# Three PSUM banks for the up products, two for the down sums

**Profile.** The page is one execution under the profiler, slowest core; times in us unless marked ns, Lnnn a source line. Parts: engine busy times, 40 slices in busy tenths (PEclk is TensorE's granted clock), DMA queues, the critical chain, the costliest instruction groups (busy, mean ns, idle before and its releaser), DMA issues.

```text
span 208.1 us, 3848 instructions
## 1 busy us (share of the span) xinstructions
PE 194.4 (93%) x1445; PEld 161.9 (78%) x1445; DVE 132.2 (64%) x424; ACT 91.7 (44%) x154; POOL 52.2 (25%) x60
## 2 busy tenths in 40 slices
PE   7989999978999999999998999998999998997992
PEld 5746554333699999999998899998899998875561
DVE  2699766577897979747561643752571672487794
ACT  2265783773343433352386234277234339404201
POOL 4226897005980104340000020130020111011120
PEclk9999999999999999999999999999999999999997
DMA  6997023100000000000000000000000000000000
GB/s 171 379 384 309 2 54 106 46 0 3 0 0 5 0 0 6 0 3 0 0 3 0 0 3 0 0 5 0 25 3 2 3 0 0 25 0 3 2 25 25
DMA packets 4988, 8.27 MB, mean 40 GB/s; under 512 B 413, under 2 KB 3178, under 8 KB 4714
## 3 DMA queue, kind: packets, MB, share of 16 engines
q1 hardware_dynamic: 4394, 7.33, 9.8%
q10 hardware_dynamic: 576, 0.71, 1.2%
HBM read 7.51 MB, written 0.52 MB: 39 GB/s over the span
## 4 chain that ended last, share of the span: by engine, by line
PE 61%; DVE 7%; ACT 4%; issue 3%; DVEq 0%; ACTq 0%
PE PS L1243 24%; PE PS L1228 7%; PE PS L1229 7%; PE PS L1232 7%; PE PS L1283 2%; PE PS L1254 2%; DVE PTs L781 2%; PE PS L1275 2%; ACT L419 1%; PE PS L990 1%; PE PS L1290 1%; ACT Pn L419 1%; PE PS L1320 1%; PE PS L1082 1%; ACT H L400 1%
## 5 line engine op out<-in xcount | busy, mean ns | idle before, releaser
L400 ACT ACTIVATE H<-PS 128x512 f32<-128x512 f32 x64 | 38.1, 596 | 69.2 <-PE PS L1232 68.9
L1243 PE MATMUL PS<-W2s,H 128*128 128x128 f32 x512 | 68.1, 277 | 0.0
L1243 PEld LDWEIGHTS PS<-W2s,H 128*128 128x128 f32 x512 | 62.6, 191 | 1.7 <-ACT H L400 0.8
L1228 PE MATMUL PS<-Zhi,W1hi 128*128 128x256 f32 x128 | 41.2, 322 | 2.1 <-ACT H L400 2.1
L1232 PE MATMUL PS<-Zlo,W1hi 128*128 128x256 f32 x128 | 36.1, 282 | 0.0
L1229 PE MATMUL PS<-Zhi,W1lo 128*128 128x256 f32 x128 | 36.0, 281 | 0.0
L236 POOL TENSOR_TENSOR rstd<-ve,mhalf 128x2 f32<-128x2 f32 x12 | 8.4, 700 | 95.3 <-DVE ve L501 95.3
L752 DVE SCALAR_TENSOR_TENSOR X<-PS,gate,X 128x128 f32<-128x128 f32 x64 | 19.4, 344 | 14.0 <-PE PS L1243 13.8
L1228 PEld LDWEIGHTS PS<-Zhi,W1hi 128*128 128x128 f32 x128 | 24.4, 191 | 3.5 <-ACT H L400 2.6
L1229 PEld LDWEIGHTS PS<-Zhi,W1lo 128*128 128x128 f32 x128 | 24.4, 190 | 0.0
L1232 PEld LDWEIGHTS PS<-Zlo,W1hi 128*128 128x128 f32 x128 | 24.1, 188 | 0.0
(11 more groups left out here) (179 smaller groups left out, 308.0 us busy)
## 6 DMA issues: line engine op xcount, KB each, us to landing
Wst<-up SPq DMA_DIRECT2D x8, 256.0 KB, 5.3
W2s<-down SPq DMA_DIRECT2D x2, 1024.0 KB, 11.4
C1s<-c SPq DMA_DIRECT2D x1, 749.0 KB, 7.6
W1s<-w SPq DMA_DIRECT2D x1, 583.0 KB, 8.8
X<-x SPq DMA_DIRECT2D x2, 256.0 KB, 4.9
out<-X SPq DMA_DIRECT2D x4, 128.0 KB, 1.8
C0s<-c ACTq DMA_DIRECT2D x1, 356.0 KB, 6.4
ctx<-ctx SPq DMA_DIRECT2D x1, 308.0 KB, 6.5
```

What stands on the lines that cost most here:

```text
L400: nc.scalar.activation(H[:, u % NH, :], PS[:, u % 2, :], ACT.Silu).then_inc(silu_ok, 1)
L1228: nc.tensor.matmul(to, hi, Zhi[:, columns_of(q)], start=(i == 0), stop=False)
L1243: last = nc.tensor.matmul(PS[:, 2 + n % NY, t * P:(t + 1) * P], H[:, u % NH, i * SQ + t * P:i * SQ + (t + 1) * P], W2s[:, e, 2 * pair + i, :],
```

**Timings so far.**

| what | before |
|---|---|
| time, median of 3 runs | 209.7 us (209.67 to 209.93) |
| profiled execution, its own time | 209.84 us |
| span of the profile | 208.1 us |
| TensorE matmuls busy | 194.4 us (93%) |
| VectorE busy | 132.2 us (64%) |
| ScalarE busy | 91.7 us (44%) |
| 512 down matmuls (L1243) | 68.1 us, 277 ns each |
| 64 SiLU (L400) | 38.1 us, 596 ns each |
| 64 gated sums (L752) | 19.4 us, 344 ns each |

**Reference program.**

```python
logits = einsum('btd,ed->bte', x, Wr)       # then softmax, the two best, gate
h = silu(einsum('btd,efd->btef', x, W1))    # up: 128 -> 512, each of 8 experts
y = einsum('btef,edf->bted', h, W2)         # down: 512 -> 128
out = einsum('bte,bted->btd', gate, y)      # gated sum, added to x
```

**Patch.** The sums of down products take turns over banks 2 and 3 alone, and bank 4, so freed, becomes the third bank of the up products. The wait of an up product for SiLU, and that of a down product for `y_used`, follow the number of banks.

```diff
 LAG = 4
 NH = 6
 NST = 4
-NY = 3
+NY = 2
+UPS = (0, 1, 4)
...
-                nc.scalar.activation(H[:, u % NH, :], PS[:, u % 2, :], ACT.Silu).then_inc(silu_ok, 1)
+                nc.scalar.activation(H[:, u % NH, :], PS[:, UPS[u % 3], :], ACT.Silu).then_inc(silu_ok, 1)
...
-                if u >= 2:
-                    pe.wait_ge(silu_ok, u - 1)
+                if u >= 3:
+                    pe.wait_ge(silu_ok, u - 2)
...
-                    to = PS[:, u % 2, i * SQ:(i + 1) * SQ]
+                    to = PS[:, UPS[u % 3], i * SQ:(i + 1) * SQ]
```

**Predicted.** The prediction took TensorE to bound the kernel where the change acts; 209.7 + 5.3 (waits for gated sums) - 2.1 (SiLU waits) = 212.9 us. It forecast 212.8 us, 8 times in 10 between 211.3 and 214.3.

**Effect.** The edit cost 1.6% of the run time.

The changed kernel takes 215.25 us (median of 4, 211.85 to 216.03) against 209.69 us before (209.67 to 209.93). The ratio is 1.0163, 95% interval 1.0121 to 1.0206; it leaves out the executions of 215.80 and 216.03 us (over 1.5% above the fastest, as is 218.59 us further down), which is why it is smaller than 215.25 / 209.69 = 1.0265. The profiled execution took 214.69 us, with a span of 212.9 us (before: 208.1).

What follows compares the result with a forecast made beforehand.

Steps and rivals of the forecast that it cites:

- The direction: Whole kernel: the change makes it slower, chance 0.92, against 0.05 for faster and 0.03 for within 0.2%.
- the waits: First down products of experts 2, 3, 4 and 6 wait on TensorE for VectorE's early gated sums, adding 5.3 us.
- shifts of 2.5, 3.0, 4.7 and 5.3 us: TensorE's accumulated delay after the first down products of experts 2, 3, 4 and 6; nothing behind absorbs it.
- VectorE's third gated sum would be late: Gated sum 2 moves from 72.60 to about 75.5 us, as VectorE's Zlo hangs on an up product behind expert 3's down.
- The SiLU waits: Up products' three waits for SiLU on TensorE, none above 0.9 us, vanish; 2.1 us come back whole.
- a restart: Weight load restarting behind expert 2's wait on TensorE: makes a wait of 2.3 us cost about 2.5.
- The way to the other side: VectorE's first gated sums early enough that the two banks are never awaited: 207.6 us, only 2.1 us of SiLU waits counting.

**Why the prediction was right, and which of its terms were off.**

The direction was right and so were the waits; the time, 215.25 us against 212.8 predicted, lies 2.4 us higher and above the range of 211.3 to 214.3, because the prediction had no term for TensorE's clock. The measured ratio, 1.0163 or 213.1 us, is close to the forecast, but that is luck in part: it rests on an execution of 214.69 us, in which the clock fell, and one of 211.85 us, in which it held. Where the clock held, the times (211.85, 212.25 and 213.29 us) lie in the range; where it fell (214.69 to 216.03 us), above it.

**Main cause.** The change makes TensorE wait for VectorE's first gated sums, which come late. With the sums over two banks alone, and the up products left on two, the kernel took 214.9 to 218.6 us beside 209.96; the whole change, run beside it, took 212.3 to 215.1. With both halves of the change put off until the first eight sums and twenty up products were through, it took 207.13 us. So the cost lies in the first quarter of the tokens, and there alone; the third up bank is a gain in both places where it was tried. The cost has two parts: 5.3 us of waiting, and, in executions where TensorE's clock fell behind the waits, 2.6 us of slower matmuls.

**The waits: right, step by step.** The prediction let the first down products of experts 2, 3, 4 and 6 wait, with shifts of 2.5, 3.0, 4.7 and 5.3 us after each. The kernel with its waits filled by useless matmuls, where the clock held, shows these shifts undisturbed. Its down products of unit 3 start 0.55 us earlier than before (61.87 for 62.42), so 0.55 is added: the first down products of experts 2, 3, 4 and 6 start at 65.93, 69.88, 75.25 and 83.48 us for 64.03, 67.46, 71.04 and 78.69 before, which is 2.45, 2.97, 4.76 and 5.34 us. That VectorE's third gated sum would be late because it hangs, over ScalarE, on a stalled TensorE, was right too. In the changed kernel's own profile the wait of expert 3 doesn't show: TensorE came there at half clock, and so late that the sum was already read. The rows before, of unit 3 and of experts 2 and 6:

```profile
62.42 1.06 PE L1243 MATMUL PS<-W2s,H 128*128 128x128 f32 x8
...
64.03 1.06 PE L1243 MATMUL PS<-W2s,H 128*128 128x128 f32 x8
...
78.69 1.06 PE L1243 MATMUL PS<-W2s,H 128*128 128x128 f32 x8
```

**The SiLU waits: right in kind, too small by 0.7 us.** The prediction took the idle time that the profile shows, 2.1 us, and allowed a restart only behind the new waits. But here, too, the interrupted stream of matmuls lost more than its idle time. Before, in the first of these waits, an up product started 1.95 us behind the start of the down product ahead of it (107.93 to 109.88), and 0.81 us is usual (106.33 to 107.14): 1.14 us lost for 0.89 us of idle:

```profile
106.33 1.05 PE L1243 MATMUL PS<-W2s,H 128*128 128x128 f32 x8
107.14 0.36 PE L1228 MATMUL PS<-Zhi,W1hi 128*128 128x256 f32 x1
...
107.93 1.06 PE L1243 MATMUL PS<-W2s,H 128*128 128x128 f32 x8
109.88 0.39 PE L1228 MATMUL PS<-Zhi,W1hi 128*128 128x256 f32 x1 [0.89 <-ACT H L400]
```

Over all three it shows in the distance of later matmuls. The transposes of the second attention's weights, one set in each of the three later quarters, came 6.51, 5.68 and 4.84 us later than before in the changed kernel, and TensorE's piece ahead of the first of these waits (two transposes at 90.38 us before, 98.05 now) 7.67 us later. So 7.67 - 4.84 = 2.83 us came back. The first and the last of these, before and then after:

```profile
90.38 0.38 PE L990 MATMUL PS<-C0s,X 128*128 128x128 f32 x2
...
176.26 1.04 PE L1275 MATMUL PS<-C0s,Pn 128*77 128x128 f32 x8
```

```profile
98.05 0.38 PE L991 MATMUL PS<-C0s,X 128*128 128x128 f32 x2
...
181.10 1.03 PE L1276 MATMUL PS<-C0s,Pn 128*77 128x128 f32 x8
```

**The clock: the step that was missed.** The prediction kept every matmul at its length of before. Behind the waits of 2.29 and 1.56 us the granted clock fell to its lower level, 0.50 of full speed in steps of half a microsecond (1.2 for 2.4 GHz), and eight down matmuls took 1.91 us for 1.06. With the waits filled, the profiled execution had a clock of 1.00 there and a span of 210.1 us instead of 212.9. Of those 2.8 us, 2.6 are the term that was lacking; the other 0.2 us is a first part that ran shorter. Without it the changed kernel came to 211.85 us, and to 212.25 and 213.29 us in a second set; with it, to 214.69 to 216.03 us. With the measured terms the sum is 209.7 + 5.3 - 2.8 = 212.2 us where the clock holds and 214.8 us where it falls behind both waits. Within each kind the executions still spread by 1.3 to 1.4 us, and what makes that spread was not found.

The account of the two profiled spans closes. Waits of 5.34 us, less 0.55 us by which the first part happened to be earlier, less 2.83 us of SiLU waits, give 1.96: with the waits filled the span grew from 208.1 to 210.1. In the changed kernel the first part was earlier by 0.36 us, and the shift at expert 6 was 86.29 - 78.69 + 0.36 = 7.96 us, 2.6 more than where the clock held; 7.96 - 0.36 - 2.83 gives 4.77 us, and the span grew from 208.1 to 212.9.

**The way to the other side**, 207.6 us if the two sum banks were never awaited, was no idle thought. Its condition did not hold, since the first sums were late; but with three sum banks kept for the first eight sums no sum was awaited, and the time fell from 209.96 to 207.13 us, 2.8 us where that way counted 2.1.

**What to carry to other kernels.**

A ring of buffers is worth its depth only where its reader is late, so look at when each reader is late, not at its mean. Here VectorE is late within the first five sums (the last one awaited is the fifth), ScalarE only from the second quarter on, and one bank served both when it changed hands between them. Price a new wait of TensorE with more than its idle time: the restart (0.25 us each here), and the clock, which may fall behind it (2.6 us here for two falls).

**What the runs showed of the hardware.**

I had not expected the clock to fall behind waits as short as 2.29 and 1.56 us in an engine that is busy before and after. Nor does it always: in the changed kernel's two profiles it fell behind both, with the sums alone behind the first only (0.57 in the window from 66 to 70 us, 1.00 from 70 to 82 us), and among eight executions of the changed kernel three kept a mean clock of 0.994 to 0.996. Thus the times of one program, 4.2 us apart at most, fall into two kinds, and 2.6 us of that is the clock's by the profiles.

The Trainium skill (TensorE: Matmul & The Clock Gate, "What's actually happening") says that the gate has two levels and goes by how busy the engine has been, as seen through a window that runs free of the kernel, so that its switching varies from run to run. The trace agrees as to the two levels and the varying: 1.91 and 1.06 us for the same eight matmuls, and mean clocks of 0.977 to 0.996 in one program. That the phase of such a window decides which wait is followed by a fall is argued from that and was not shown here.

That the fall comes from the idleness is what filling the waits shows: with 19 useless matmuls in them the profiled execution kept 1.00 through the stretch, and the other two had means of 0.994 and 0.997. Three executions are few: if the filling did nothing, all three would have held in about 1 of 19 cases, an estimate from the three of eight of the changed kernel that held. Beside them stand the 10 executions, 6 of the kernel before and 4 with the change put off, that have no such waits and no mean clock below 0.993.
